# Gates' rows sent from one tile to all partitions, and a new order in the front and the experts

**Profile.** The page is one execution under the profiler, slowest core; times in us unless marked ns, Lnnn a source line. Parts: engine busy times, 40 slices in busy tenths (PEclk is TensorE's granted clock), DMA queues, the critical chain, the costliest instruction groups (busy, mean ns, idle before and its releaser), DMA issues.

```text
span 173.4 us, 2461 instructions; the slowest of 8 cores (165.9 to 173.4 us)
## 1 busy us (share of the span) xinstructions
PE 161.4 (93%) x783; PEld 111.3 (64%) x783; DVE 119.8 (69%) x238; ACT 100.4 (58%) x192; POOL 103.4 (60%) x92
## 2 busy tenths in 40 slices
PE   6967999998999999999999999999976999999990
PEld 2525776766474765567455628888835888888980
DVE  4449479997787896969683862748248785699044
ACT  3170367978767785778585944547642454487021
POOL 4449857679948775799920320530047889999221
PEclk9997599999999999999999999999996999999998
DMA  6793412172202200302120334000099957000001
GB/s 123 225 290 124 125 31 59 36 217 90 63 25 90 84 26 1 112 24 91 61 87 1 93 94 123 0 0 6 15 175 313 404 202 232 4 4 0 0 0 62
DMA packets 7621, 16.10 MB, mean 93 GB/s; under 512 B 1140, under 2 KB 2616, under 8 KB 7608
## 3 DMA queue, kind: packets, MB, share of 16 engines
q1 hardware_dynamic: 7032, 14.50, 27.8%
q10 hardware_dynamic: 576, 1.44, 3.1%
HBM read 13.58 MB, written 0.85 MB: 83 GB/s over the span
## 4 chain that ended last, share of the span: by engine, by line
PE 74%; DMA 12%; ACT 5%; DVE 3%; POOL 1%; issue 1%; ACTq 1%; SPq 0%; DVEq 0%; POOLq 0%
PE ps_acc L754 9%; PE ps_score L740 8%; PE ps_score L741 7%; DMA prob<-in_key_tables 5%; PE ps_guard L696 4%; DMA k_b<-spill_gate 4%; PE ps_acc L958 3%; PE ps_acc L957 3%; PE ps_acc L960 3%; PE ps_turn L696 3%; PE ps_turn L681 2%; PE ps_guard L878 2%; PE ps_turn L934 2%; DMA stage<-in_keys 2%; PE ps_turn L940 2%; PE ps_turn L935 2%
## 5 line engine op out<-in xcount | busy, mean ns | idle before, releaser
L1085 DVE TENSOR_REDUCE rowmax<-ps_guard 128x1 f32<-128x512 f32 x34 | 22.8, 686 | 10.3 <-PE ps_guard L696 10.2
L1501 POOL TENSOR_TENSOR u_b<-rot_a,u_a 78x512 fp32r<-78x512 f32 x16 | 20.6, 1286 | 11.4 <-ACT u_a L1321 11.2
L1559 POOL TENSOR_TENSOR u_b<-prob,u_a 128x512 fp32r<-128x512 f32 x12 | 15.3, 1291 | 16.3 <-ACT u_a L1443 16.0
L740 PE MATMUL ps_score<-u_a,k_a 128*128 128x512 f32 x56 | 23.0, 411 | 0.9 <-ACT prob L1389 0.8
L1489 POOL TENSOR_TENSOR rot_a<-rot_a,rot_b 128x512 f32<-128x512 f32 x16 | 20.5, 1280 | 4.1 <-DVE rot_b L1081 3.9
L741 PE MATMUL ps_score<-u_b,k_b 107*128 107x512 f32 x56 | 22.2, 396 | 0.0
L1085 DVE TENSOR_REDUCE rowmax<-ps_turn 128x1 f32<-128x512 f32 x30 | 19.9, 686 | 0.1
L1389 ACT ACTIVATE prob<-ps_score 128x512 f32<-128x512 f32 x28 | 16.4, 596 | 4.8 <-PE ps_score L741 4.2
L1389 ACT ACTIVATE over_vals<-ps_score 128x512 f32<-128x512 f32 x24 | 14.1, 596 | 7.4 <-PE ps_score L741 7.4
L754 PE MATMUL ps_acc<-prob,vhead 128*32 128x512 f32 x64 | 16.5, 604 | 0.0
L740 PEld LDWEIGHTS ps_score<-u_a,k_a 128*128 128x128 f32 x56 | 10.5, 188 | 7.3 <-ACT prob L1389 2.1
(11 more groups left out here) (268 smaller groups left out, 412.7 us busy)
## 6 DMA issues: line engine op xcount, KB each, us to landing
k_b<-spill_gate SPq DMA_DIRECT2D x6, 512.0 KB, 6.5
k_a<-spill_gate SPq DMA_DIRECT2D x5, 512.0 KB, 9.9
stage<-in_keys SPq DMA_DIRECT2D x8, 256.0 KB, 3.2
stage<-in_values SPq DMA_DIRECT2D x8, 256.0 KB, 3.1
u_b<-u_a SPq DMA_DIRECT2D x8, 112.0 KB
prob<-in_main SPq DMA_DIRECT2D x1, 643.0 KB, 11.3
prob<-in_key_tables ACTq DMA_DIRECT2D x1, 512.0 KB, 9.5
tables_pack<-in_tables ACTq DMA_DIRECT2D x1, 512.0 KB, 11.5
```

The costliest lines, as they stand in the source:

```text
L740: mm(o, k_a[:, slot(h), keys_at], u_a[:, slot(h), :], start=True, stop=False)
L1085: eng.tensor_reduce(rowmax[:, n // TICKS, n % TICKS:n % TICKS + 1], work["guard", n][0], X, ALU.max)\
L1501: eng.tensor_tensor(u_b[0:D, slot(h), :], rot_a[0:D, h % 2, :], u_a[0:D, slot(h), :].bitcast(F32), ALU.subtract).then_inc(s["u_lo_done"], 1)
L1559: eng.tensor_tensor(lo, hidden_of(e), hi.bitcast(F32), ALU.subtract).then_inc(s["hid_lo_done"], 1)
```

**Old kernel.**

| what | value |
|---|---|
| profiled execution, time | 175.22 us |
| its slowest core, span | 173.4 us |
| TensorE matmuls busy | 161.4 us (93%) |
| VectorE / ScalarE / GpSimd busy | 119.8 / 100.4 / 103.4 us |
| chain that ended last | PE 74%, DMA 12%, ACT 5%, DVE 3% |
| two largest DMA items of the chain, by line | `prob<-in_key_tables` 5%, `k_b<-spill_gate` 4% |
| first matmul of the first turn starts (L681) | 13.89 us |
| first use of a sent gate row starts (L1217) | 130.80 us |
| GpSimd's low part of an expert's hidden tile (L1559) | 1291 ns each |
| granted clock of TensorE, 130 to 140 us | 0.83 of full speed, against 1.00 before and after |
| most bytes in a slice of the span (40 slices) | 404 GB/s |

**Task.**

```python
x = _layernorm(src, ln1_g, ln1_b)
q = (x @ wq).reshape(Bs, Ss, H, HD)
k = (x @ wk).reshape(Bs, Ss, H, HD)
v = (x @ wv).reshape(Bs, Ss, H, HD)
...
ac = jnp.einsum('bihd,bjhd->bhij', q, k)
bd_full = jnp.einsum('bihd,phd->bhip', q, p)     # p from sines and cosines of the distance
...
att = jax.nn.softmax((ac + bd) * scale, axis=-1)
attn_out = jnp.einsum('bhij,bjhd->bihd', att, v).reshape(Bs, Ss, Ds) @ wo
src = src + attn_out
x2 = _layernorm(src, ln2_g, ln2_b)
sel = jax.nn.sigmoid(x2 @ sel_w)
scores, idx = jax.lax.top_k(sel, K)
gate = (jax.nn.one_hot(idx, E, dtype=sel.dtype) * scores[..., None]).sum(-2)
h = jax.nn.relu(jnp.einsum('bsd,edh->bseh', x2, keys))
moe_out = jnp.einsum('bseh,ehd,bse->bsd', h, values, gate)
return src + moe_out
```

**Patch.** In the front, the keys' two tables become two packs: `k_a`'s goes out ahead of the cosines and sines on ScalarE's queue, `k_b`'s late on SyncE's, behind the main weights. ScalarE makes the first two copies of `k_a` and VectorE the next two, later than the first turn's weights and queries; GpSimd copies none. The second pair of turn weights, a chunk of the experts' keys and some smaller pieces move to earlier steps.

In the experts, the tensor in memory goes: each row of `gate_rows` is sent to the 128 partitions by a transfer of its own. The gates are transposed one expert earlier, the spreading matmuls stand between the last four hidden layers, VectorE and ScalarE run some stored experts ahead, and an expert's output follows without a lag of three steps.

```diff
 HELD = 24
-GATES_AT = 7
-FUSE_LAG = 2
-OUT_LAG = 3
+GATES_AT = 6
+ROWS_AHEAD = 4
+FUSE_LAG = 1
+HIDDEN_LAG = 2
+HIGH_AHEAD = 3
 PARTS = 8
...
     "back": [("wq_last", 2 * P), ("wp_last", 2 * P)],
+    "key_a": [("k_a", S)],
+    "key_b": [("k_b", S)],
     "tables": [("cos", S), ("sin", S)],
-    "key_tables": [("k_a", S), ("k_b", S)],
     "main": [("Wq", 2 * P), ("Wk", 2 * P), ("Wv", 2 * P), ("WoT", 2 * P), ("biases", 6), ("bo", P), ("wv", P)],
     "late": [("wo", P), ("sel", E), ("pick", E)],
 }
 WIDTH = {name: sum(n for _, n in parts) for name, parts in PACKS.items()}
-SETUP = ("main", "front", "turn", "back", "key_tables")
-
-
-def build(nc, x, first_in, front_in, turn_in, back_in, tables_in, key_tables_in, main_in, late_in, keys, values, out):
+SETUP = ("main", "front", "turn", "back", "key_a", "key_b")
+
+
+def build(nc, x, first_in, front_in, turn_in, back_in, key_a_in, key_b_in, tables_in, main_in, late_in, keys, values, out):
     spill_k = nc.dram_tensor("spill_k", (2, P, S), F32, kind="Internal").ap()
-    spill_gate = nc.dram_tensor("spill_gate", (E, S), F32, kind="Internal").ap()
 
...
 
-        BESIDE_FRONT = {"main0": -6, "w1": -2, "q2": 0, "main2": 1, "ka": 2, "xnT": 3, "v": 5, "q3": 6, "y": 6, "vm0": 9,
-                        "kb": 10, "vm1": 12}
+        BESIDE_FRONT = {"w1": -6, "main0": -6, "kb0": -1, "q2": 0, "main2": 1, "ka": 2, "xnT": 3, "v": 5, "q3": 6, "y": 6,
+                        "vm0": 9, "kb": 10, "vm1": 12}
 
...
             at = n % len(sent_room)
-            return sent_room[at][:, (e - STORED) % SENT, :], (s_sent[at], 16 * (n // len(sent_room) + 1))
+            return sent_room[at][:, (e - STORED) % SENT, :], (s_sent[at], 16 * SENT * (n // len(sent_room) + 1))
 
...
 
-        MOE_TICKS = range(E + OUT_LAG)
+        MOE_TICKS = range(E)
+
+        def hidden_at(t):
+
+            e = STORED + 4 + t - HIDDEN_LAG
+            return e if STORED + 4 <= e < E else None
 
...
             eng.dma_start(xin[:, 0:half, :].rearrange("p t d -> p (t d)"), x[:, 0:half * P]).then_inc(s["x_in"], 16)
-            for name, src in (("first", first_in), ("front", front_in), ("main", main_in), ("back", back_in),
-                              ("late", late_in)):
+            for name, src in (("first", first_in), ("front", front_in), ("back", back_in), ("main", main_in),
+                              ("key_b", key_b_in), ("late", late_in)):
                 eng.dma_start(packs[name], src).then_inc(s[f"{name}_in"], 16)
...
             quads = [range(QH * q, QH * q + QH) for q in range(2)]
-            eng.wait_ge(s["ka_copied"], 1)
+            eng.wait_ge(s["ka_first"], 1)
             eng.wait_ge(s["k_hi_done"], 1)
...
 
-                if q == 1:
-                    eng.wait_ge(s["ka_copied_a"], 1)
+                eng.wait_ge(s[("ka_copied", "ka_copied_a")[q]], 1)
                 eng.wait_ge(s["k_hi_spilled"], 16)
                 k_rows(2 * q, (range(2, QH), quads[1])[q], "a")
                 eng.wait_ge(s["k_lo_spilled"], 16)
                 eng.wait_ge(s["kb_copied"], q + 1)
-                eng.wait_ge(s["kb_copied_p"], 1)
                 k_rows(2 * q, quads[q], "b")
...
                     quad_rows(1)
+                if m == 4:
+                    chunk(0)
                 if m == 11:
-                    for c in range(STAGE):
+                    for c in range(1, STAGE):
                         chunk(c)
...
             eng.wait_ge(s["gate_rows_done"], 1)
-            eng.dma_start(spill_gate, gate_rows).then_inc(s["gate_spilled"], 16)
-            eng.wait_ge(s["gate_spilled"], 16)
             eng.wait_ge(s["pv_done"], NQ * T)
             for e in range(STORED, E, SENT):
                 n = (e - STORED) // SENT
                 at = n % len(sent_room)
                 if n >= len(sent_room):
                     eng.wait_ge(s["fused_gated"], SENT * (n - len(sent_room) + 1))
-                eng.dma_start(sent_room[at], spill_gate[e:e + SENT, :].partition_broadcast(P)).then_inc(s_sent[at], 16)
+                for i in range(SENT):
+                    eng.dma_start(sent_room[at][:, i, :], gate_rows[e + i:e + i + 1, :].unsqueeze(1).to_broadcast([1, P, S]))\
+                        .then_inc(s_sent[at], 16)
 
...
                 hidden(k)
+                if k == STORED:
+                    wait("pick_done", 1)
+                    wait("gateT_done", 1)
+                if k >= STORED:
+                    gate_row(k - STORED)
                 if k == 1:
...
                     main_attend(3)
-            wait("pick_done", 1)
-            wait("gateT_done", 1)
-            gate_row(0)
-            for t in MOE_TICKS:
-                if t + 1 < STORED:
-                    gate_row(t + 1)
-                if OUT_LAG <= t < OUT_LAG + HELD:
-                    expert_out(t - OUT_LAG)
-                e = fused_at(t - 1)
-                if e is not None and e + 4 < E:
-                    hidden(e + 4)
+            for t in range(HELD):
+                if t + ROWS_AHEAD < STORED:
+                    gate_row(t + ROWS_AHEAD)
+                expert_out(t)
+                if hidden_at(t) is not None:
+                    hidden(hidden_at(t))
 
...
 
-            wait("key_tables_in", 16)
-            eng.tensor_copy(k_a[:, 0:QH, :], part("k_a").unsqueeze(1).to_broadcast([P, QH, S]))\
-                .then_inc(s["ka_copied"], 1)
             turn_weights(0)
             turn_queries(0)
-            wait("k_hi_done", 1)
-            eng.tensor_tensor(k_lo, ps_score[:, 1, :], k_hi.bitcast(F32), ALU.subtract).then_inc(s["k_lo_done"], 1)
 
...
                     turn_queries(1)
-                if n == 0:
+                    wait("k_hi_done", 1)
+                    eng.tensor_tensor(k_lo, ps_score[:, 1, :], k_hi.bitcast(F32), ALU.subtract)\
+                        .then_inc(s["k_lo_done"], 1)
                     turn_weights(1)
+                    wait("key_a_in", 16)
+                    eng.tensor_copy(k_a[:, 2:QH, :], part("k_a").unsqueeze(1).to_broadcast([P, QH - 2, S]))\
+                        .then_inc(s["ka_copied"], 1)
                 for piece in at_front(n):
...
 
+            for e in range(ROWS_AHEAD):
+                stored(e)
             for t in MOE_TICKS:
-                if t < STORED:
-                    stored(t)
+                if t + ROWS_AHEAD < STORED:
+                    stored(t + ROWS_AHEAD)
                 e = fused_at(t)
...
             eng.dma_start(xin[:, half:T, :].rearrange("p t d -> p (t d)"), x[:, half * P:S]).then_inc(s["x_in2"], 16)
-            for name, src in (("turn", turn_in), ("key_tables", key_tables_in), ("tables", tables_in)):
+            for name, src in (("turn", turn_in), ("key_a", key_a_in), ("tables", tables_in)):
                 eng.dma_start(packs[name], src).then_inc(s[f"{name}_in"], 16)
...
             eng.activation(k_hi, ps_score[:, 1, :], ACT.Copy).then_inc(s["k_hi_done"], 1)
+            wait("key_a_in", 16)
+            for h in range(2):
+                i = eng.activation(k_a[:, h, :], part("k_a"), ACT.Copy)
+            i.then_inc(s["ka_first"], 1)
             query(1)
-            wait("key_tables_in", 16)
-            key_tables(range(2))
 
...
                         eng.activation(xnT[:, :], acc, ACT.Copy).then_inc(s["xnT_ready"], 1)
+                    elif piece == "kb0":
+                        wait("key_b_in", 16)
+                        key_tables(range(QH))
                     elif piece == "ka":
...
                 relu(e)
+            for e in range(HIGH_AHEAD):
+                high(e)
             for t in MOE_TICKS:
                 e = fused_at(t)
                 if e is not None and e >= HELD:
                     held_high(e)
-                if t < HELD:
-                    high(t)
+                if t + HIGH_AHEAD < HELD:
+                    high(t + HIGH_AHEAD)
             def tanh(n, t):
...
             eng.memset(turn_own[:, 0:2 * QH, :].bitcast(F32), 0.0).then_inc(s["own_cleared"], 1)
+            wait("var_ready", 1)
+            eng.tensor_tensor(rstd[:, 1, :], var[:, 1, :], minus_half[:, 1, :], ALU.pow).then_inc(s["rstd_ready"], 1)
             wait("var_ready", 2)
-            eng.tensor_tensor(rstd[:, 1, :], var[:, 1, :], minus_half[:, 1, :], ALU.pow).then_inc(s["rstd_ready"], 1)
             eng.tensor_tensor(rstd[:, 0, :], var[:, 0, :], minus_half[:, 0, :], ALU.pow).then_inc(s["xn_rstd"], 1)
...
 
-            wait("key_tables_in", 16)
-            for g in range(2, QH):
-                i = eng.tensor_copy(k_b[:, g, :], part("k_b"))
-            i.then_inc(s["kb_copied_p"], 1)
             wait("xn_rstd", 1)
             for t in range(T):
                 eng.tensor_scalar(xn[:, t, :], xin[:, t, :], mv[:, t, 0:1], rstd[:, 0, t:t + 1],
                                   ALU.subtract, ALU.mult).then_inc(s["xn_ready"], 1)
+            eng.memset(turn_own[:, 2 * QH:H, :].bitcast(F32), 0.0).then_inc(s["own_cleared"], 1)
 
```

(11 more changed lines are left out.)

**Forecast.** TensorE, which fills most of the span between the two touched stretches, was taken to wait in both. From 174.3 us, 2.3 for the front and 3.0 for the experts were subtracted: 169.0 us, range 165.0 to 172.8.

**Outcome.** The kernel now needs 85.1% more time.

The changed kernel takes 321.25 us (median of 2 runs, 321.09 to 321.42) against 174.34 us before: a ratio of 1.851, with a 95% interval of 1.814 to 1.888. The profiled execution took 321.09 us; its slowest core's span is 319.3 us. All cores are alike (316.8 to 319.3 us).

The account below looks back on a forecast made before the run.

Parts of the forecast that it names:

- The step that failed: Experts: without the stop in memory, first sent gates near 124.5 us, then 256 KB an expert every 1.4 to 1.6 us.
- The rival: Experts' gate transfers: one partition can't feed all engines; 10 us each, 220 for 22, kernel about 350 us; chance 0.15.
- Its remark: On the skill page's 27.6 GB/s for partitions 0 to 3: no transfer of the trace before reads one row so often.
- The front's gain: Front: only half the key tables ahead of the cosines, first turn near 11.4 instead of 13.9; about 2.3 us saved.
- the 3.0 us that were counted: Experts: of 5.0 us TensorE loses from 126.26 to 135.43, 3.0 saved; GpSimd's remainders still hold back the first outputs.

**Why the prediction was wrong.**

The prediction was 169.0 us, 165.0 to 172.8; the kernel takes 321.25. One step failed, and it outweighs all others.

**The step that failed: that without the stop in memory the first sent gates would be there near 124.5 us, and an expert's 256 KB every 1.4 to 1.6 us after that.** The first use of sent gates came at 136.96 us. Each transfer sends one row to 128 partitions and so reads one partition 128 times. This is the main cause of the outcome: with the tensor in memory put back alone the kernel took 166.67 us in place of 321.25, so these reads cost 154.6 us, and the rest of the change, some 7 us faster than the kernel before, hides a little of that. A single such transfer took 11.2 us by itself, against 2.3 us for as many bytes from 128 partitions, and it moves 26.4 GB/s beyond a fixed 1.3 us. In the kernel, 22 of them took 188.9 us from the first issue to the last use, 8.6 us each, and VectorE's product of the hidden tile with the gates stood still 11 to 18 us at each of the 11 pairs of experts. The kernel of 166.67 us kept every new order (ratio to before 0.959, 95% interval 0.953 to 0.966). With the transfers kept on the chip, but each reading all 128 rows of the tile, the changed kernel took 166.02 us and each landed in 2.5 us. So neither the number of transfers, nor their rows of 2 KB, nor the path within the chip is slow, only the one partition at the source.

**The rival was named, and given too small a chance.** The prediction's strongest way to slower was this: one partition read at a sixteenth of the 404 GB/s of the busiest slice, 10 us a transfer, 220 in all, about 350 us. It had the mechanism and nearly the size: 8.6 us a transfer, 189 in all. It was given 0.15, though the trace of before had nothing that spoke against it: there every row of gates sent to all partitions came from memory. Its remark that no transfer there read one row so often holds for rows on the chip alone: the way back read each row of memory 128 times, 512 KB in 6.71 us. The Trainium skill's page SBUF — State Buffer, section "Door 1: The DMA port swizzle (why `[64,N]` ≈ `[32,N]`)", gives 27.6 GB/s for partitions 0 to 3; the single transfers here agree, with 26.4 GB/s for one partition. The same section has partitions share ports, which by its formula puts rows 0 to 15 on 4 and rows 0, 8 to 120 on 8; the trace agrees in the order and nearly in the ratio: 256 KB from the first took 3.1 us and from the second 1.7, the fixed part taken off.

**The front's gain was there on the slowest core, and more than was counted; on a fast core it was not.** The prediction took 2.3 us from the key tables, which no longer lie ahead of the first turn (its own two times, 13.9 and 11.4, are 2.5 apart). From the slowest core before to the slowest of the changed kernel, the first turn's matmul came 1.8 us earlier (12.06 for 13.89) and the first exponential 4.7 (29.43 for 34.15). TensorE's granted clock from 10 to 20 us is 1.00 there, where it was 0.77, with 9.81 us busy for 7.75. But the cores of the kernel before were not alike:

```profile
core 1: 165.9 us, clock 0.999
...
core 5: 173.4 us, clock 0.967
```

The copy of the key tables started at 8.93 to 11.20 us and the first exponential at 29.68 to 34.15, core 5 last in both; in the changed kernel all cores have that exponential at 28.84 to 29.90. On core 1, whose clock was already 1.00, the first turn did not move (12.15 and 12.24) and the exponential came 0.5 us earlier. So the sum priced one late core, and left out that its clock was lower there. No run took the pieces of the front apart, so their shares stay open.

**The experts' orders gave the slowest core the 3.0 us that were counted, but a core that didn't wait only half of that.** From the subtraction that ends the gates to the end of the span, the slowest core before took 54.2 us (119.21 to 173.4). Core 0 of the kernel with the tensor in memory put back took 50.7 (113.78 to 164.5), and with the 128-partition source 49.8 (114.41 to 164.2). But the slowest core before had waited for its gates and then ran from 130 to 140 us at a granted clock of 0.83. Cores 1 and 4 before waited for no gates, kept 1.00, and took 51.0 and 51.1; the same two cores took 49.6 and 49.8 with the tensor put back, and 49.6 and 49.5 with the 128-partition source. So the new orders are worth about 1.4 us where nothing waits, and by this comparison the rest of the 3.5 to 4.4 us is the wait and the clock that the slowest core lost. Leaving out the stop in memory, which was to make the gain possible, carried little of it: with the gates begun earlier and more work ahead of them, TensorE's wait for the round trip was 0.72 us on core 0, at most 1.62 on any core, and none on four of the eight.

**What to carry to other kernels.**

Before a row is sent from a tile to all partitions, price the read, not only the write: one partition gave about 26 GB/s here, and 128 copies of 2 KB are 256 KB at that rate. A round trip through memory (1.65 us out, then reads that aren't held by one partition) was far cheaper, and it cost almost nothing where enough work stood ahead of the first use. When several changes come in one, a loss in one can hide a gain in the others: here the rest of the change alone was 4% faster. And before a gain is put down to a piece of work, look at more than the slowest core: from the kernel before to the one with the tensor put back, core 1 went only from 165.9 to 163.1 us.

**What the runs showed of the hardware.**

- From 120 to 300 us the DMA engines of the changed kernel were 88% busy and moved 31 GB/s; the kernel before moved 404 in a slice with a like busy share. So the busy share must count packets that wait, and the bytes have to be read beside it.
- Transfers that read one partition also block the queue behind them: an issue, 0.59 us while there was room, took 6.4 to 9.7 us later, and at most 0.61 us when the source was 128 partitions.
- Rows 0 to 15 as a source took 4.4 us for 256 KB and rows 0, 8 to 120 took 3.0, with the same number of partitions and copies.
- In the kernel the 22 transfers came to 30.5 GB/s, a little above the 26.4 of one partition alone. The distances between pairs' first uses are 12.6 to 19.7 us; from the pair of rows 16 and 17 on they alternate, 19.1 to 19.7 into the first pair of each four rows and 12.6 to 13.9 into the second. No run was made to explain either.
